# A two-layer graph network on one core: the last, partly filled group of edges is laid out tile by tile and gathered with fewer, fuller gathers

## The chip, the cores and the metric

The program runs on one core of one Trainium2 chip. The metric is device time in microseconds (us), the median of three runs. One more execution was recorded by the hardware profiler; its span, its own time and its rows are what is read below.

Engines in the rows: PE is TensorE (PEld is its weight load), DVE is VectorE, ACT is ScalarE, POOL is GpSimd, SP is SyncE. A "q" behind a name (DVEq, SPq) is the engine's instruction queue: register work, drains and the issuing of transfers.

## The reference, cut to what matters

```python
# x: 6250 x 256, edge_attr: 200000 x 128, src/dst: 200000, sorted by dst
def layer0(x):                       # message passing, MLP, batch norm
    e   = edge_attr @ W_edge + b_edge
    msg = relu(x[src] + e)
    h   = (1 + eps) * x + segment_sum(msg, dst)
    h   = relu(h @ W1 + b1) @ W2 + b2
    return relu(batchnorm(h))
def layer1(h):                       # attention with 4 heads
    z  = h @ W                       # per head
    e  = leaky_relu(es[src] + ed[dst])
    alpha = softmax of e over the edges of one dst
    return segment_sum(alpha * z[src], dst)
x = layernorm(x + layer0(x))
x = layernorm(x + layer1(x))
```

## The kernel before, in words

The 200000 edges, sorted by destination, are padded to 196 groups of 1024 edges: 8 tiles (J = 8) of 128 edges each. In both layers the same loop runs over the groups, as 49 rounds of 4 (RING = 4: four slots u = 0 to 3 in SBUF; group g sits in slot g mod 4 in round i = g div 4). The first round stands ahead of the loop; POOL also has the last round written out behind its loop (`peeled=1`), so that it can know the last group when the program is built. DVE, PE, ACT and SP run the last round inside their loops.

For each group, POOL issues 8 indirect transfers (L404), one for each tile: transfer j fetches, for the 128 partitions, the row of the source node that partition's edge j names. In layer 0 the rows come from x (256 floats, `in_x`), in layer 1 from the table `z_tab` (260 floats). Each adds 16 to the semaphore `rows_in[u]` of its slot. POOL waits ahead of a group until its slot is free (`agg_ready`), and between the fourth and the fifth transfer for the edge products of an earlier group.

Inside a group of 1024, edge number 8p + j lies in partition p, tile j. The last group, 195, holds only 320 edges, 40 partitions of 8; `filled` (L339) says so, and its 8 transfers fetch 40 rows each instead of 128. The other rows of the slot keep what an earlier group left there, and their destination is a node that does not exist.

DVE waits for a group's rows with a count that grows by 128 each round:

```python
dve.wait_ge(layer0.rows_in[u], 16 * J * (i + 1))      # L1167, layer 0, ahead of L1143
dve.wait_ge(L.rows_in[u], 16 * J * (i + 1))           # L841, layer 1, ahead of L842
```

In layer 0 that wait stands first in a group, right behind the previous group's `dve.drain()` (L1164); then DVE adds the bias (L1143), adds PE's edge products (L1148, PE L1020), makes the one-hot matrix (L1154), and adds the window that PE turned two groups ago into the node sums (L1162). In layer 1 DVE makes the one-hot (L909), sums the destination scores (L839), drains (L840), waits for the rows, adds their scores (L842), goes on to the exponent (ACT L799, L802), scales the rows (L954), makes the transposed one-hot of the next group (L873) and adds an earlier window (L863). PE sums a group's rows by destination (L1028 and L685).

Where the edges of a chunk of 448 nodes (14 chunks) are complete at the end of a round, all engines leave the loop, finish these nodes and go back into it. `value_load` reads an integer from SBUF into a register of the engine that asks; DVE does so once for each group already, for the place of the window (L1159, L878), and twice with each chunk (L309).

Between the layers POOL clears the sums (L1337) and fetches the first four groups of layer 1.

Of the kernel before, what the change touches and what calls it, by code (L numbers as in the profile page):

```python
# [22 lines left out]
ALU = mybir.AluOpType  # L23
# [15 lines left out]
GROUP = P * J  # L39
GROUPS = -(-EDGES // GROUP)  # L40
EPAD = GROUPS * GROUP
RING = 4
ROUNDS = GROUPS // RING
PAIRS = J // 2
# [25 lines left out]
def build(nc, t):  # L70
    with ExitStack() as ctx:
# [64 lines left out]
        counts = sb("counts", [P, 1])  # L136
        is_early = sb("is_early", [1, 2, CHUNKS + 1])
        single = sb("single", [1, 1], I32)
        zero_f = sb("zero_f", [P, 1])
        node_ends = sb("node_ends", [1, 2, CHUNKS + 2], I32)  # L140
        fin_stats = sb("fin_stats", [P, TILES, 6])
# [194 lines left out]
                    finish_nodes(c, GROUPS)  # L336
            finish_nodes(CHUNKS - 1, GROUPS)

        def filled(g):  # L339
            return -(-(EDGES - (GROUPS - 1) * GROUP) // J) if isinstance(g, int) and g == GROUPS - 1 else P  # L340

        def last_outputs(eng, first_part, rest, last, c0):

# [6 lines left out]
        def first_round(i):  # L350
            return isinstance(i, int) and i == 0

        def pass_loads(sp, L, layer, fast=False):
            again = int(layer == 1 and not fast)

            def load_ends(i, u, g):

                of_padding = isinstance(g, int) and g == GROUPS
                base = 0 if of_padding else sp.value_load(plan[0:1, 0, bass.ds(g, 1)], min_val=0, max_val=NODES)
                if not (first_round(i) and g < 2):  # L360
                    sp.wait_ge(L.spread_hot, g - 1)
# [12 lines left out]

            def body(i, u, g):
                if layer == 0 and first_round(i):
                    return
                if not first_round(i):
                    sp.wait_ge(L.rows_in[u], 16 * J * (i + again))
                if not (fast and first_round(i)):  # L380
                    sp.dma_start(idx[:, u, :], t["src_idx"][g]).then_inc(L.idx_in[u], 16)
                if layer == 0:
                    sp.wait_ge(L.edge_done, PAIRS * (g - RING + 1))
                    sp.dma_start(edge_in[:, u, :], t["edge_t"][g]).then_inc(L.edge_in[u], 16)
                elif fast:
                    load_ends(i, u, g)
                else:
                    if not first_round(i):
                        sp.wait_ge(L.group_done, g - RING + 1)
                    sp.dma_start(expo[:, u, :], expo_tab[g]).then_inc(L.edge_in[u], 16)  # L390
            rounds(sp, body)
            if layer == 0:
                last_nodes(sp, load_nodes, 0)
            if fast and layer == 1:
                load_ends(ROUNDS, 0, GROUPS)
            if layer == 1:
                lo = (CHUNKS - 1) * CHUNK
                sp.wait_ge(f_half, 1)
                sp.dma_start(t["out"][lo + 2 * SUB:lo + 3 * SUB, :], out_c[0:SUB, 2, :]).then_inc(f_out, 16)
                sp.dma_start(t["out"][lo + 3 * SUB:NODES, :], out_c[0:TAIL - 3 * SUB, 3, :]).then_inc(f_out, 16)  # L400

        def gather(L, table, width, u, count=P, tiles=range(J)):
            for j in tiles:
                nc.gpsimd.indirect_dma_start(  # L404
                    rows[0:count, u, j, 0:width], None, table,
                    bass.IndirectOffsetOnAxis(ap=idx[0:count, u, j:j + 1], axis=0)).then_inc(L.rows_in[u], 16)

        def pass_gathers(pool, L, layer, begun=False):
            table, width = (t["x"], D) if layer == 0 else (z_tab, ROW)
            again = int(layer == 1 and not begun)  # L410

            def body(i, u, g):
                close = layer == 1 and begun
                if not first_round(i):
                    pool.wait_ge(L.agg_ready if close else L.group_done, g - RING + 1 + close)
                    pool.sem_inc(passed, 1)
                pool.wait_ge(L.idx_in[u], 16 * (i + again) + 16)
                if not first_round(i):
                    pool.sem_inc(passed, 1)
                if close:  # L420
                    gather(L, table, width, u, filled(g), range(J // 2))
                    pool.wait_ge(L.edge_done, g)
                    pool.sem_inc(passed, 1)
                    gather(L, table, width, u, filled(g), range(J // 2, J))
                else:
                    gather(L, table, width, u, filled(g))
            rounds(pool, body, begun=begun, peeled=1)

        def turn(pe, L, dst_sem):
# [401 lines left out]
        def pass_vector(dve, L, layer, fast=False):  # L831
            window_base = dve.alloc_register(f"window_base{layer}{fast}")

            def score_edges(i, u, g):

                js = lambda ap: ap.rearrange("p (j h) -> p j h", j=J)
                parts = banks[0][:, 0:J * PARTS * HEADS].rearrange("p (j q h) -> p j h q", j=J, q=PARTS)
                dve.wait_ge(L.edge_done, g + 1)
                dve.tensor_reduce(js(score[:, 2, :]), parts, AX.X, ALU.add)  # L839
                dve.drain()  # L840
                dve.wait_ge(L.rows_in[u], 16 * J * (i + 1))  # L841
                dve.tensor_tensor(js(score[:, 0, :]), js(score[:, 2, :]), rows[:, u, :, D:ROW], ALU.add)  # L842
                dve.tensor_scalar(score[:, 1, :], score[:, 2, :], es_top[:, 0:1], None, ALU.add)
                dve.drain()
                dve.scalar_tensor_tensor(lrelu[:, :, :], score[:, 0:2, :], SLOPE, score[:, 0:2, :], ALU.mult, ALU.max)
                dve.drain()
                dve.tensor_scalar(score[:, 2, :], lrelu[:, 0, :], 0.0, NEG_NEAR, ALU.is_equal, ALU.mult)
                dve.tensor_tensor(score[:, 0, :], lrelu[:, 0, :], lrelu[:, 1, :], ALU.subtract)
                dve.drain()
                dve.tensor_tensor(expo[:, u, :], score[:, 0, :], score[:, 2, :], ALU.add).then_inc(L.scored, 1)  # L850
# [151 lines left out]
        def single0_gathers(pool):  # L1002
            def body(i, u, g):
                pool.wait_ge(layer0.agg_ready, g - RING + 1)
                pool.sem_inc(passed, 1)
                pool.wait_ge(layer0.idx_in[u], 16 * i + 16)
                pool.sem_inc(passed, 1)
                gather(layer0, t["x"], D, u, filled(g), range(J // 2))
                pool.wait_ge(edges_done, g - 1)
                pool.sem_inc(passed, 1)  # L1010
                gather(layer0, t["x"], D, u, filled(g), range(J // 2, J))
            rounds(pool, body, begun=True, peeled=1)

        def single0_matmuls(pe):
# [122 lines left out]
        def single0_vector(dve):  # L1137
# [26 lines left out]
                dve.drain().then_inc(layer0.group_done, 1)  # L1164

            def body(i, u, g):
                dve.wait_ge(layer0.rows_in[u], 16 * J * (i + 1))  # L1167
                add_bias(u)
                dve.drain()
                add_edges(u, g)  # L1170
                make_onehot(u, g)
                if not (first_round(i) and g < 2):
                    add_window((u - 2) % RING, g - 2)
# [47 lines left out]
        def _(sp):  # L1221
# [19 lines left out]
            one_window = sp.value_load(single[0:1, 0:1], min_val=0, max_val=1)  # L1241
            with sp.If(one_window < 1):
                pass_loads(sp, layer0, 0)
            with sp.Else():
                single0_loads(sp)

# [13 lines left out]
            for c in range(4):  # L1260
                load_x(c)
            for u in range(RING):
                sp.wait_ge(layer0.rows_in[u], 16 * J * ROUNDS)
                sp.dma_start(idx[:, u, :], t["src_idx"][u]).then_inc(layer1.idx_in[u], 16)
            for c in range(CHUNKS):
                if c + 4 < CHUNKS:
# [15 lines left out]
            with sp.If(bounded < 1):  # L1282
# [7 lines left out]
                with sp.Fori(0, GROUPS // 2) as i:  # L1290
                    for u in range(2):
                        g = i * 2 + u
                        sp.wait_ge(s_rows[u], 2 * 16 * J * i)
                        sp.dma_start(idx[:, u, :], t["src_idx"][g]).then_inc(s_idx[u], 16)
                        sp.dma_start(idx[:, 2 + u, :], t["dst_idx"][g]).then_inc(s_idx[u], 16)
                    for u in range(2):
                        g = i * 2 + u
# [206 lines left out]
        def _(dve):  # L1504
# [11 lines left out]
            dve.memset(mean_w[:, :], 1.0 / D)  # L1516
            dve.memset(ln_eps[:, :], LN_EPS)
            dve.memset(bn_eps[:, :], BN_EPS)
            dve.memset(acc[:, 0, :], 0.0)

            dve.wait_ge(wz_in, 48)
# [268 lines left out]
```

## Time and profile before

| what | value |
|---|---|
| median of three runs | 4162.72 us (4160.52 to 4165.17) |
| the profiled execution: its own time | 4139.84 us |
| its span, first to last instruction | 4138.0 us |
| POOL busy | 3021.5 us (73% of the span), 3136 gathers among it |
| PE busy | 2910.3 us (70%) |
| DVE busy | 2653.4 us (64%) |
| ACT busy | 746.7 us (18%) |
| DMA engines, mean busy share | about half in every slice of the span |

The profiled execution ran 22.88 us below the median; around its span lie 1.84 us. Busy shares are means over the whole span; they say nothing about the ends of the two passes over the edges, which is where the last group is.

### The profile page before, as it was taken

What the parts mean: (1) busy time and instruction counts of PE and PEld (TensorE: products, weight loads), DVE (VectorE), ACT (ScalarE), POOL (GpSimd) and SP (SyncE); (2) the same over time, 40 slices, a digit from 0 to 9 for tenths busy, and PEclk for the clock granted to TensorE, in tenths of its full rate; (3) what the DMA queues carried; (4) which work ended last, traced back from release to release, by engine and by line L of the source; (5) the groups of instructions that cost most, each with busy time, mean ns of one, the idle gap of its engine ahead of it and who ended that gap; (6) DMA issues with size and microseconds to landing.
All of it is one profiled execution on the core that took longest, in us unless ns stands there. A gap on an engine that the chain in (4) does not pass through costs nothing.

```text
span 4138.0 us, 51303 instructions
## 1 busy us (share of the span) xinstructions
PE 2910.3 (70%) x12812; PEld 2315.1 (56%) x12813; DVE 2653.4 (64%) x4473; ACT 746.7 (18%) x1302; POOL 3021.5 (73%) x3229
## 2 busy tenths in 40 slices
PE   6787788887888888888846666565565665555666
PEld 5666666666666666666634444444444444444444
DVE  6656666656666656666656666666666666666666
ACT  2222222222222222222500000101011011111111
POOL 7777777777777777777377777777777777777675
PEclk9999999999999999999978788878787777787777
DMA  5555555555555555555455555555555555555553
GB/s 181 161 156 157 160 160 157 164 156 163 158 159 164 166 154 165 168 162 154 121 162 157 158 159 160 158 158 158 157 156 153 161 156 154 153 158 156 152 156 115
DMA packets 321267, 650.03 MB, mean 157 GB/s; under 512 B 149823, under 2 KB 170537, under 8 KB 321225
## 3 DMA queue, kind: packets, MB, share of 16 engines
q0 software_dynamic: 150272, 413.00, 34.5%
q1 hardware_dynamic: 164681, 230.37, 17.6%
q10 hardware_dynamic: 6272, 6.19, 0.5%
q8 instruction: 14, 0.23, 0.0%
q14 instruction: 28, 0.23, 0.0%
HBM read 636.22 MB, written 13.08 MB: 157 GB/s over the span
## 4 chain that ended last, share of the span: by engine, by line
PE 22%; POOL 20%; issue 18%; DVE 14%; DMA 12%; DVEq 7%; ACT 4%; SPq 0%; POOLq 0%; ACTq 0%
POOL rows L404 20%; PE psum L1020 11%; DMA rows<-z_tab,idx 8%; DVE rows L1148 6%; DMA rows<-in_x,idx 3%; DVEq L882 3%; DVE rows L1143 3%; PE psum L685 3%; PE psum L1028 2%; ACT rows L1092 2%; DVE hot_t L873 2%; PE psum L1037 1%; DVEq L878 1%; PE psum L1053 1%; PE psum L1061 1%
## 5 line engine op out<-in xcount | busy, mean ns | idle before, releaser
L404 POOL DMA_INDIRECT rows<-z_tab,idx x1568 | 1495.9, 954 | 539.9 <-issue 451.4
L404 POOL DMA_INDIRECT rows<-in_x,idx x1568 | 1490.1, 950 | 482.0 <-issue 434.5
L685 PE MATMUL psum<-rows,onehot 128*128 128x260 f32 x3136 | 1010.2, 493 | 0.0
L685 PEld LDWEIGHTS psum<-rows,onehot 128*128 128x128 f32 x3136 | 792.1, 259 | 183.1
L1020 PE MATMUL psum<-weights,edge_room 128*128 128x256 f32 x3136 | 779.8, 406 | 11.2 <-issue 8.7
L1143 DVE TENSOR_TENSOR rows<-rows,psum 128x2048 f32<-128x2048 f32 x196 | 448.3, 2287 | 525.8 <-DMA rows<-in_x,idx 520.2
L1028 PE MATMUL psum<-rows,onehot 128*128 128x256 f32 x3136 | 708.8, 379 | 0.0
L1020 PEld LDWEIGHTS psum<-weights,edge_room 128*128 128x128 f32 x3136 | 630.7, 206 | 103.3 <-issue 11.6
L1092 ACT ACTIVATE rows<-rows 128x2048 f32<-128x2048 f32 x196 | 374.4, 1910 | 1481.9 <-DVE rows L1148 1481.9
L1028 PEld LDWEIGHTS psum<-rows,onehot 128*128 128x128 f32 x3136 | 595.8, 190 | 81.0
L1148 DVE TENSOR_TENSOR rows<-rows,psum 128x2048 f32<-128x2048 f32 x196 | 448.4, 2288 | 212.0 <-PE psum L1020 197.5
L667 PE MATMUL psum<-ed_win,hot_t 128*128 128x12 bf16 x1576 | 72.0, 172 | 712.7 <-DVE hot_t L873 712.6
L954 DVE TENSOR_TENSOR rows<-rows,psum 128x1024 f32<-128x1024 f32 x392 | 461.1, 1217 | 75.4 <-ACT psum L802 75.4
L667 PEld LDWEIGHTS psum<-ed_win,hot_t 128*128 128x128 bf16 x1576 | 54.5, 100 | 791.7 <-issue 412.1
L1037 PE MATMUL psum<-ident,agg_sb 128*128 128x128 f32 x392 | 90.0, 313 | 358.4 <-ACT agg_sb L1096 319.4
L799 ACT ACTIVATE rows<-expo 128x32 f32<-128x32 f32 x196 | 44.9, 229 | 1607.8 <-DVE expo L850 1607.8
L842 DVE TENSOR_TENSOR score<-score,rows 128x32 f32<-128x32 f32 x196 | 37.9, 194 | 431.0 <-DMA rows<-z_tab,idx 425.8
L909 DVE TENSOR_TENSOR onehot<-dst_off,psum 128x1024 f32<-128x1024 f32 x196 | 239.3, 1221 | 88.9 <-issue 88.8
L1037 PEld LDWEIGHTS psum<-ident,agg_sb 128*128 128x128 f32 x392 | 40.9, 146 | 440.7 <-ACT agg_sb L1096 212.2
L1154 DVE TENSOR_TENSOR onehot<-dst_off,psum 128x1024 f32<-128x1024 f32 x196 | 238.0, 1214 | 0.0
L873 DVE TENSOR_SCALAR hot_t<-dst_t,node_at 128x256 bf16<-128x256 int32 x788 | 237.9, 365 | 0.1
L695 PE MATMUL psum<-ident,agg_sb 128*128 128x128 f32 x392 | 109.5, 374 | 95.5 <-issue 80.7
(145 smaller groups left out, 1589.4 us busy)
## 6 DMA issues: line engine op xcount, KB each, us to landing
dst_t<-in_dst_jp SPq DMA_DIRECT2D x197, 512.0 KB
edge_room<-in_edge_t SPq DMA_DIRECT2D x196, 512.0 KB, 3.8
rows<-in_x,idx POOLq DMA_INDIRECT x1568
rows<-z_tab,idx POOLq DMA_INDIRECT x1568
z_tab<-edge_room SPq DMA_DIRECT2D x14, 455.0 KB, 5.1
idx<-in_src_idx SPq DMA_DIRECT2D x392, 4.0 KB, 1.6
dst_t<-in_x_t SPq DMA_DIRECT2D x14, 448.0 KB, 5.6
rows<-in_x_t SPq DMA_DIRECT2D x14, 448.0 KB, 5.2
```

What stands on the lines that cost most here:

```text
L404: nc.gpsimd.indirect_dma_start(rows[0:count, u, j, 0:width], None, table, bass.IndirectOffsetOnAxis(ap=idx[0:count, u, j:j + 1], axis=0)). ...
L685: last = pe.matmul(banks[4 + u % 2][0:WIN, 0:width], onehot[:, u % 2, j, :], rows[:, u, j, 0:width], start=(j == 0), stop=(j == J - 1))
L873: last = dve.tensor_scalar(hot_t[:, part], dst_t[:, u % 2, part], node_at[:, bass.ds(g, 1)], None, ALU.is_equal)
L909: dve.tensor_tensor(onehot[:, hot, :, :], off.unsqueeze(2).to_broadcast([P, J, WIN]), iota_ps.unsqueeze(1).to_broadcast([P, J, WIN]), ALU. ...
L954: dve.tensor_tensor(z, z, w.unsqueeze(3).to_broadcast([P, J // 2, HEADS, HEAD_D]), ALU.mult).then_inc(L.msg_ready, 1)
L1020: last = pe.matmul(banks[j // 2][:, (j % 2) * D:(j % 2 + 1) * D], edge_in[:, u, j * P:(j + 1) * P], w_edge[:, :], start=True, stop=True)
L1028: last = pe.matmul(banks[4 + u % 2][:, 0:D], onehot[:, u % 2, j, :], rows[:, u, j, 0:D], start=(j == 0), stop=(j == J - 1))
L1037: last = pe.transpose(banks[6 + u % 2][:, k * WIN:(k + 1) * WIN], agg_sb[:, k * P:(k + 1) * P], ident[:, :])
L1092: act.activation(rows[:, u, :, 0:D], rows[:, u, :, 0:D], ACT.Relu).then_inc(layer0.msg_ready, 1)
L1143: dve.tensor_tensor(all_rows, all_rows, bias_turn[(u + 1) % 2].unsqueeze(1).to_broadcast([P, J, D]), ALU.add)
L1148: dve.tensor_tensor(all_rows, all_rows, psum[:, 0:PAIRS, :].rearrange("p b (j d) -> p (b j) d", j=2), ALU.add).then_inc(added, 1)
L1154: dve.tensor_tensor(onehot[:, u % 2, 0:n, :], here.unsqueeze(2).to_broadcast([P, n, WIN]), iota_sum[u % 2].unsqueeze(1).to_broadcast([P, n ...
```

## The change

The last group's 1024 places are filled the other way round: edge number 128j + p lies in partition p, tile j. So its 320 edges fill tiles 0 and 1 and half of tile 2 (`LAST_TILES` = 3). POOL fetches it in both layers with 3 transfers of 128 rows, without the wait in their middle, in place of 8 transfers of 40 rows. The host lays out the four arrays that follow the edges (`src_idx`, `dst_pm`, `dst_jp`, `edge_t`) the same way; a further input, `src_seq`, keeps the old order for a branch that doesn't run with these inputs.

As the last group now adds 48 and not 128 to `rows_in[3]`, the count that DVE waits for in slot 3 no longer follows the formula in the last round. DVE has that round inside its loop, so it now reads the count from a small table in SBUF: one `value_load` ahead of the rows' wait for every group of slot 3 but the first, in both layers (48 + 48). The table is made at the program's start, by two instructions and a drain on DVE.

```diff
+LAST_TILES = -(-(EDGES - (GROUPS - 1) * GROUP) // P)
...
+        rows_due = sb("rows_due", [1, ROUNDS], I32)
...
-        def filled(g):
-            return -(-(EDGES - (GROUPS - 1) * GROUP) // J) if isinstance(g, int) and g == GROUPS - 1 else P
+        def is_last(g):
+            return isinstance(g, int) and g == GROUPS - 1
...
+        def gather_all(L, table, width, u, g):
+
+            gather(L, table, width, u, range(LAST_TILES if is_last(g) else J))
+
+        def rows_here(dve, L, i, u):
+
+            if u == RING - 1 and not first_round(i):
+                due = dve.value_load(rows_due[0:1, bass.ds(i, 1)], min_val=16 * J, max_val=16 * J * ROUNDS)
+                dve.wait_ge(L.rows_in[u], due)
+            else:
+                dve.wait_ge(L.rows_in[u], 16 * J * (i + 1))
...
-                if close:
-                    gather(L, table, width, u, filled(g), range(J // 2))
+                if close and is_last(g):
+                    gather_all(L, table, width, u, g)
+                elif close:
+                    gather(L, table, width, u, range(J // 2))
...
-                dve.wait_ge(L.rows_in[u], 16 * J * (i + 1))
+                rows_here(dve, L, i, u)
                 dve.tensor_tensor(js(score[:, 0, :]), js(score[:, 2, :]), rows[:, u, :, D:ROW], ALU.add)
...
-                gather(layer0, t["x"], D, u, filled(g), range(J // 2))
+                if is_last(g):
+                    gather_all(layer0, t["x"], D, u, g)
+                    return
+                gather(layer0, t["x"], D, u, range(J // 2))
...
             def body(i, u, g):
-                dve.wait_ge(layer0.rows_in[u], 16 * J * (i + 1))
+                rows_here(dve, layer0, i, u)
                 add_bias(u)
...
-                sp.wait_ge(layer0.rows_in[u], 16 * J * ROUNDS)
+                sp.wait_ge(layer0.rows_in[u], 16 * (J * ROUNDS - (J - LAST_TILES) * (u == RING - 1)))
...
+            dve.tensor_scalar(rows_due[:, :], iota_i[0:1, 0:ROUNDS], float(16 * J), float(16 * J), ALU.mult, ALU.add)
+            dve.drain()
+            dve.tensor_scalar(rows_due[:, ROUNDS - 1:], rows_due[:, ROUNDS - 1:], float(16 * (J - LAST_TILES)), None,
+                              ALU.subtract)
...
+    def tiled(a):
+        last = a[EPAD - GROUP:].reshape((J, P) + a.shape[1:]).swapaxes(0, 1).reshape((GROUP,) + a.shape[1:])
+        return np.concatenate([a[:EPAD - GROUP], last])
+    src_q, dst_q, edge_q = (tiled(a) for a in (src_p, dst_p, edge_p))
```

Two places show how the instructions stand. The first is DVE in layer 1, inside the loop, slot 3, from the one-hot (L909 before, L930 now) to the first instruction that needs the gathered rows (L842 before, L863 now); drains are not listed. Before:

```order
L909 TENSOR_TENSOR onehot<-dst_off,psum 128x1024
L838 REGISTER_ALU
L839 TENSOR_REDUCE score<-psum 128x32
L842 TENSOR_TENSOR score<-score,rows 128x32
L843 TENSOR_SCALAR score<-score,es_top 128x32
```

And the same place now, where `rows_due` is the table of counts:

```order
L930 TENSOR_TENSOR onehot<-dst_off,psum 128x1024
L859 REGISTER_ALU
L860 TENSOR_REDUCE score<-psum 128x32
L422 REGISTER_ALU
L422 TENSOR_LOAD rows_due
L422 ISA x2
L863 TENSOR_TENSOR score<-score,rows 128x32
L864 TENSOR_SCALAR score<-score,es_top 128x32
```

Four queue instructions came in between the reduction with its drain and the wait for the rows; nothing else in the loop's body moved.

The second place is DVE in layer 0, slot 3, from the previous group's window (L1162 before, L1186 now) to the addition of the edge products (L1148 before, L1172 now). Before:

```order
L1162 TENSOR_TENSOR acc<-acc,psum 128x2x128
L1143 TENSOR_TENSOR rows<-rows,psum 128x8x256
L1146 REGISTER_ALU
L1148 TENSOR_TENSOR rows<-rows,psum 128x8x256
L1154 ISA
```

And now:

```order
L1186 TENSOR_TENSOR acc<-acc,psum 128x2x128
L422 REGISTER_ALU
L422 TENSOR_LOAD rows_due
L422 ISA x2
L1167 TENSOR_TENSOR rows<-rows,psum 128x8x256
L1170 REGISTER_ALU
L1172 TENSOR_TENSOR rows<-rows,psum 128x8x256
```

Here too the four stand behind a drain (that of the window) and ahead of the wait for the rows.

## Rows read from the trace of the kernel before

**Rows 1.** The page's costliest groups: operation, count, busy us, mean ns, idle before, releaser.

```profile
L404 POOL DMA_INDIRECT rows<-z_tab,idx x1568 | 1495.9, 954 | 539.9 <-issue 451.4
L404 POOL DMA_INDIRECT rows<-in_x,idx x1568 | 1490.1, 950 | 482.0 <-issue 434.5
```

**Rows 2.** Who waited for whom, whole span: us in total, times, longest us.

```profile
POOL rows L404 <- issue: 885.9, 2870, 1.9
DVE rows L1143 <- DMA rows<-in_x,idx: 520.2, 168, 4.0
DVE score L842 <- DMA rows<-z_tab,idx: 425.8, 162, 5.7
...
POOL rows L404 <- PE psum L685: 65.2, 53, 4.3
...
POOL rows L404 <- PE psum L1028: 27.6, 79, 3.9
```

**Rows 3.** Timeline, end of layer 0: start us, us, instruction, [idle before <- releaser].

```profile
1964.47 0.92 POOL L404 DMA_INDIRECT rows<-in_x,idx  x1 [0.30 <-issue]
...
1972.98 0.91 POOL L404 DMA_INDIRECT rows<-in_x,idx  x1 [0.30 <-issue]
...
1975.47 0.42 DVE L1162 TENSOR_TENSOR acc<-acc,psum 128x256 f32 x1
1976.01 2.29 DVE L1143 TENSOR_TENSOR rows<-rows,psum 128x2048 f32<-128x2048 f32 x1
...
1980.61 2.29 DVE L1148 TENSOR_TENSOR rows<-rows,psum 128x2048 f32<-128x2048 f32 x1 [2.32 <-PE psum L1020]
...
1996.19 10.77 POOL L1337 MEMSET acc<- 128x12800 f32 x1 [22.29 <-PE psum L1053]
```

**Rows 4.** Timeline, end of layer 1.

```profile
4103.39 0.92 POOL L404 DMA_INDIRECT rows<-z_tab,idx  x1 [0.30 <-issue]
...
4111.90 0.92 POOL L404 DMA_INDIRECT rows<-z_tab,idx  x1 [0.30 <-issue]
...
4113.86 0.25 DVE L839 TENSOR_REDUCE score<-psum 128x32 f32<-128x96 f32 x1
4114.34 0.19 DVE L842 TENSOR_TENSOR score<-score,rows 128x32 f32<-128x32 f32 x1 [0.24 <-DMA rows<-z_tab,idx]
...
4118.27 1.14 DVE L873 TENSOR_SCALAR hot_t<-dst_t,node_at 128x256 bf16<-128x256 int32 x4
...
4119.10 0.94 ACT L545 COPY weights<-node_x 128x896 f32 x1
...
4119.55 0.35 PE L667 MATMUL psum<-ed_win,hot_t 128*128 128x12 bf16 x8 [0.80 <-DVE hot_t L873]
...
4120.09 1.09 PE L508 MATMUL psum<-ident,weights 128*112 128x128 f32 x8 [0.18 <-ACT weights L545]
```

**Rows 5.** DVE's queue in layer 1, L878: count, duration ns min/median/max, first and last start.

```profile
L878 DVEq FUSED_REGOPS  x340: 46/190/190, 2116.0 to 4124.1; - x170
L878 DVEq TENSOR_LOAD <-plan x196: 299/305/321, 2115.6 to 4123.7; - x196
L878 DVEq SEQ_ASSERT  x196: 23/23/33, 2116.2 to 4124.3; - x196
```

**Rows 6.** Timeline of DVE behind the last chunk that is finished inside the loop.

```profile
4088.07 1.22 DVE L909 TENSOR_TENSOR onehot<-dst_off,psum 128x1024 f32<-128x1024 f32 x1 [1.39 <-issue]
...
4096.55 0.25 DVE L839 TENSOR_REDUCE score<-psum 128x32 f32<-128x96 f32 x1
4096.88 0.19 DVE L842 TENSOR_TENSOR score<-score,rows 128x32 f32<-128x32 f32 x1
```

**Rows 7.** Timeline of DVE, two groups of slot 3: group 55 of layer 1, group 179 of layer 0.

```profile
2645.66 0.19 DVE L842 TENSOR_TENSOR score<-score,rows 128x32 f32<-128x32 f32 x1 [2.04 <-DMA rows<-z_tab,idx]
...
1815.96 2.29 DVE L1143 TENSOR_TENSOR rows<-rows,psum 128x2048 f32<-128x2048 f32 x1 [0.39 <-DMA rows<-in_x,idx]
```

**Rows 8.** Timeline of DVE at the program's start.

```profile
15.68 0.26 DVE L1534 CAST first_f<-node_x 128x196 f32<-128x196 int32 x1 [3.60 <-DMA node_x<-in_dst_pm]
```

More of the change, by code:

```diff
@@ L389, in body @@
                         sp.wait_ge(L.group_done, g - RING + 1)
-                    sp.dma_start(expo[:, u, :], expo_tab[g]).then_inc(L.edge_in[u], 16)
-            rounds(sp, body)
+                    of = expo_tab[g]
+                    if is_last(g):
+                        of = of.rearrange("p c -> (p c)").rearrange("(j p h) -> p j h", p=P, h=HEADS)
+                        sp.dma_start(expo[:, u, :].rearrange("p (j h) -> p j h", j=J), of).then_inc(L.edge_in[u], 16)
+                    else:
+                        sp.dma_start(expo[:, u, :], of).then_inc(L.edge_in[u], 16)
+            rounds(sp, body, peeled=int(layer == 1 and not fast))
             if layer == 0:
@@ L400, in pass_loads, with gather @@
                 sp.dma_start(t["out"][lo + 3 * SUB:NODES, :], out_c[0:TAIL - 3 * SUB, 3, :]).then_inc(f_out, 16)
-        def gather(L, table, width, u, count=P, tiles=range(J)):
+        def gather(L, table, width, u, tiles=range(J)):
             for j in tiles:
                 nc.gpsimd.indirect_dma_start(
-                    rows[0:count, u, j, 0:width], None, table,
-                    bass.IndirectOffsetOnAxis(ap=idx[0:count, u, j:j + 1], axis=0)).then_inc(L.rows_in[u], 16)
+                    rows[:, u, j, 0:width], None, table,
+                    bass.IndirectOffsetOnAxis(ap=idx[:, u, j:j + 1], axis=0)).then_inc(L.rows_in[u], 16)
+        def gather_all(L, table, width, u, g):
[4 more added lines that the diff above has]
+                dve.wait_ge(L.rows_in[u], due)
+            else:
+                dve.wait_ge(L.rows_in[u], 16 * J * (i + 1))
         def pass_gathers(pool, L, layer, begun=False):
@@ L419, in body @@
                     pool.sem_inc(passed, 1)
-                if close:
-                    gather(L, table, width, u, filled(g), range(J // 2))
+                if close and is_last(g):
+                    gather_all(L, table, width, u, g)
+                elif close:
+                    gather(L, table, width, u, range(J // 2))
                     pool.wait_ge(L.edge_done, g)
                     pool.sem_inc(passed, 1)
-                    gather(L, table, width, u, filled(g), range(J // 2, J))
+                    gather(L, table, width, u, range(J // 2, J))
                 else:
-                    gather(L, table, width, u, filled(g))
+                    gather(L, table, width, u)
             rounds(pool, body, begun=begun, peeled=1)
@@ L1007, in body @@
                 pool.sem_inc(passed, 1)
-                gather(layer0, t["x"], D, u, filled(g), range(J // 2))
+                if is_last(g):
+                    gather_all(layer0, t["x"], D, u, g)
+                    return
+                gather(layer0, t["x"], D, u, range(J // 2))
                 pool.wait_ge(edges_done, g - 1)
                 pool.sem_inc(passed, 1)
-                gather(layer0, t["x"], D, u, filled(g), range(J // 2, J))
+                gather(layer0, t["x"], D, u, range(J // 2, J))
             rounds(pool, body, begun=True, peeled=1)
@@ L1243, in _ @@
                 pass_loads(sp, layer0, 0)
+                sp.wait_ge(layer0.rows_in[RING - 1], 16 * J * ROUNDS)
             with sp.Else():
@@ L1293, in _ @@
                         sp.wait_ge(s_rows[u], 2 * 16 * J * i)
-                        sp.dma_start(idx[:, u, :], t["src_idx"][g]).then_inc(s_idx[u], 16)
+                        sp.dma_start(idx[:, u, :], t["src_seq"][g]).then_inc(s_idx[u], 16)
                         sp.dma_start(idx[:, 2 + u, :], t["dst_idx"][g]).then_inc(s_idx[u], 16)
@@ L1760 @@
         "x": x,
-        "src_idx": src_p.reshape(GROUPS, P, J),
+        "src_idx": src_q.reshape(GROUPS, P, J),
+        "src_seq": src_p.reshape(GROUPS, P, J),
         "dst_idx": dst_p.reshape(GROUPS, P, J),
-        "dst_pm": dst_p.reshape(GROUPS, P, J).transpose(1, 0, 2).reshape(P, GROUPS * J),
+        "dst_pm": dst_q.reshape(GROUPS, P, J).transpose(1, 0, 2).reshape(P, GROUPS * J),
         "dst_ext": np.concatenate([end, dst_p, end]).reshape(1, EPAD + 2),
-        "dst_jp": np.concatenate([dst_p, np.full(GROUP, NODES, np.int32)]).reshape(GROUPS + 1, P, J)
+        "dst_jp": np.concatenate([dst_q, np.full(GROUP, NODES, np.int32)]).reshape(GROUPS + 1, P, J)
                     .transpose(0, 2, 1).reshape(GROUPS + 1, 1, GROUP),
@@ L1768 @@
         "last": dst_p[GROUP - 1::GROUP].reshape(1, GROUPS),
-        "edge_t": edge_p.reshape(GROUPS, P, J, EDGE_D).transpose(0, 3, 2, 1).reshape(GROUPS, EDGE_D, GROUP),
+        "edge_t": edge_q.reshape(GROUPS, P, J, EDGE_D).transpose(0, 3, 2, 1).reshape(GROUPS, EDGE_D, GROUP),
         "x_t": by_half(x_t),
```

## The prediction

> **What bounds the kernel now.** I read the page's costliest groups first. The two gather lines of POOL are the largest work that has no other work to hide behind: 1568 gathers in each layer at 950 and 954 ns, with idle time before them that is nearly all "issue" [rows 1]. In the list of waits that issue time is 885.9 us over 2870 gathers, 0.31 us each, so POOL begins a gather every 0.95 + 0.30 = 1.25 us and a group of eight takes it 10.0 us; 196 groups twice make 3930 us of the 4138 us span. Real waits of POOL are few: 27.6 us on PE's sums in layer 0, of which all but one stall of 3.9 us are the usual 0.3 us, and 65.2 us on those of layer 1 [rows 2]. DVE is the engine that waits for POOL: 168 of 196 groups of layer 0 found rows missing, 520.2 us together, and 162 of 196 in layer 1, 425.8 us [rows 2]. So inside the two passes POOL sets the pace, and DVE has about 2.6 us to spare in such a group.
>
> The change touches POOL only in group 195, so the next view is the timeline at the two ends; there the reader is to ask whether anybody waits for that group's rows. In layer 0 its eight gathers run from 1964.47 to 1973.89. DVE takes the rows up at 1976.01, right behind its own window addition, which ends at 1975.47 + 0.42 = 1975.89: no wait for a transfer stands before it. What follows waits too, and for PE: L1148 sits idle for 2.32 us until the edge products are there [rows 3]. Behind the layer, POOL itself waits 22.29 us for the last node product before it may go on [rows 3]. In layer 1 the eight gathers run from 4103.39 to 4112.82, and L842 waits for the rows, but only for 0.24 us [rows 4]. The reason is the same in both: the chunk of nodes finished after group 191 held DVE and PE up while POOL ran ahead, so over the last four groups they are the ones that are late.
>
> **The change, part by part.**
>
> *Fewer gathers.* A gather of 40 rows costs POOL 0.92 us at the ends of its list, against 0.95 for one of 128 rows [rows 1, 3, 4]; the count of gathers matters, not that of rows. Eight at 0.92 + 0.30 were 9.8 us, three at 1.25 are 3.8 us: POOL is done 6.0 us earlier in each layer. Of that the path gets what a consumer waited. In layer 0 that is nothing. In layer 1 it is at most the 0.24 us ahead of L842, less the 0.08 us that always lie there (L839 ends at 4096.80, L842 starts at 4096.88 with no wait [rows 6]): 0.16 us. The wait in the middle of the group that POOL drops costs nothing either, as the gathers before and after it follow at the usual 0.30 us.
>
> *The load of the count.* In every group of slot 3 but the first, DVE's queue now does four things behind a drain and ahead of the rows' wait: compute the address, load, and two register steps. The same form stands at L878: 305 ns for the load, 190 for the step behind it, 46 for the address, 23 for the check [rows 5]; the sum is 0.56 us without the time between them, the lower bound. For the upper one I take DVE's return from the last chunk: ahead of L909 lie 1.39 us in which it waits for nothing, and that place has two such loads behind a drain and two branches [rows 6]; half is 0.70 us. The load here is one and has no branch, but has gaps: I take 0.65 us.
>
> On the Trainium skill's page "DMA: Bandwidth & Descriptors", section "Latency and other measured facts", the floor of a `tensor_load` is about 600 ns. This trace has the instruction at 299 to 321 ns [rows 5], half of it; by the page the sequence would be about 0.86 us as an estimate, and the time below 0.2 us longer.
>
> Where does this hide? In the wait for rows: DVE asks for the count while the transfers still land, so an idle time of w us before that place, 0.1 of which always lies there, costs max(0, 0.75 − w). In layer 1 the 48 groups of slot 3 after the first round wait 2.04 us or more (the least is group 55 [rows 7]), all but group 195, with 0.24 [rows 4]. Most important, the group that precedes each finished chunk is of slot 3, and the stalls of POOL behind those chunks start from it; there, too, DVE waits 2 us or more, so these stalls don't grow. In layer 0, 43 of 48 groups wait 0.88 us or more, and five are short: 7, 123, 163, 179 (0.39 us [rows 7]) and 195 (0.12 us [rows 3]). These five lie where DVE catches up behind a chunk while POOL runs on at full pace; a DVE that is a few tenths of a us later catches up a little later, and POOL doesn't see it. In group 195 the delay goes into the 2.32 us that L1148 waits for PE anyway [rows 3]. Without that cover it would be 0.63 us, and the other four, with 0.50, 0.48, 0.59 and 0.39 us of idle time, 1.0 us more.
>
> So one place is left, group 195 of layer 1. L842 could start 0.08 us behind L839, the load makes it 0.73, and it was 0.24: 0.49 us later, the gathers' 0.16 already counted (0.40 and 0.54 with the bounds). From there the delay goes through the scaling of the rows to L873, whose result PE needs for L667 at 4119.55, 0.35 us long. Next on PE is L508, which starts at 4120.09 because ACT's copy ends at 4120.04 [rows 4]; ACT's copy doesn't depend on group 195. PE is free at 4119.90, so 0.19 us are swallowed, and PE's last sum, and with it the end, moves by 0.49 − 0.19 = 0.30 us (0.21 to 0.35).
>
> *The table and the other edits.* Two small instructions and a drain on DVE at the start, about half a microsecond, lie ahead of a 3.60 us wait for the destinations [rows 8]: nothing. SP's two waits change only in their count. The host's new order changes no instruction's shape.
>
> **Sum.** 4139.84 + 0.30 = 4140.1 us for the profiled execution. The median of the runs shown stands 22.9 us above it; the same step on the median gives 4162.72 + 0.3 = **4163.0 us**. A difference of less than 0.2% (8.3 us) is about what a measurement of this kernel can't tell from none, so the forecast is: no change.
>
> **The rivals.**
>
> *The ends are gather-bound after all (faster).* POOL's list is the longest work in the trace [rows 1], and if rows arrived last at both ends, ten gathers less would give 2 × 6.0 = 12 us: 4150.7. Against it stand the 0.12 us without a wait and the 0.24 us with one. It would take the runs that are timed to have POOL later against DVE than the profile by over 2 us in the last four groups; the median's 0.5% over 40 us of catching up is 0.2 us. 5 in 100.
>
> *The loads lie open (slower).* If DVE had no time to spare in slot 3, 96 loads of 0.65 us would add 62 us: 4225. The place that decides is the group before each finished chunk of layer 1: if the wait for rows there were under 0.65 us, each of the 13 stalls behind the chunks finished inside the loop would start later, and 13 × 0.65 = 8.5 us would just pass the 0.2%. For it speaks that the load stands behind a drain, where nothing runs beside it; against it that these waits are 2 us and more. 5 in 100, near 4172.
>
> *Transfers land otherwise.* Arrays lie elsewhere in memory. The last gather of layer 1 leaves POOL at 4112.82 and its rows are used at 4114.34 [rows 4], so a landing takes some 1.5 us. Inside the passes POOL's pace hides that, but each of the 13 stalls and the two ends sees it. A landing a third longer or shorter, 0.5 us, is 15 × 0.5 = 7.5 us, 4155.5 or 4170.5, still inside 0.2%; 6 in 100 for more, half on each side.
>
> **How the numbers follow.** The forecast has 84 in 100, all within 0.2%. Faster by more: 5 + 3 = 8. Slower by more: 5 + 3 = 8. The range takes the forecast with the landing's 7 us on either side, 4156 to 4170. The bounds of the load's price move the sum by 0.1 us, the five short waits of layer 0, if nothing covered them, by 1.7 us, both well inside it.
>
> **What would show it.** Right: three gathers on POOL for group 195 and the same pace before; in slot 3 one more load of about 305 ns in DVE's queue, while the wait for rows ends when it ended; L1143 of group 195 about 0.65 us behind its place, L1148 of it unmoved; L842 of group 195 some 0.7 us behind L839 with no wait for a transfer; POOL's waits on PE in layer 1 still near 65 us. Wrong: L1148 or PE's last sum starting microseconds earlier (the first rival), stalls of POOL that grew by half a microsecond each (the second), or waits for rows longer or shorter throughout (the third).

## The result and the profile after

The changed kernel takes 4175.35 us (median of 7 runs, 4172.23 to 4178.75); the kernel before, in 7 runs beside it, 4162.0. The ratio is 1.0035 with a 95% interval of 1.0025 to 1.0045: slower, outside the range that was forecast. The profiled execution took 4178.09 us, its span is 4176.0 us, 38.0 more than the span before. That is more than the 13.35 us between the medians, as the profiled execution of the kernel before (4139.84 us) was quicker than all seven that were timed (4156.64 us and more).

The page's costliest groups are read first again (columns as in [rows 1]). The gathers of the changed kernel:

```profile
L411 POOL DMA_INDIRECT rows<-z_tab,idx x1563 | 1502.1, 961 | 544.9 <-issue 446.7
L411 POOL DMA_INDIRECT rows<-in_x,idx x1563 | 1504.8, 963 | 481.9 <-issue 430.4
```

There are five fewer in each layer, and yet POOL is busy for longer: one takes 963 and 961 ns where it took 950 and 954 [rows 1]. The reader is to do one product here: 13 ns × 1563 = 20.3 us in layer 0, 7 ns × 1563 = 10.9 us in layer 1, 31.2 of the 38.0 us together. Not all of it will turn out to belong to the change.

The waits of the changed kernel answer to [rows 2]:

```profile
POOL rows L411 <- issue: 877.1, 2842, 1.9
DVE rows L1167 <- DMA rows<-in_x,idx: 538.5, 167, 4.5
DVE score L863 <- DMA rows<-z_tab,idx: 440.5, 159, 4.7
POOL rows L411 <- PE psum L706: 74.3, 63, 5.2
...
POOL rows L411 <- PE psum L1052: 22.5, 57, 5.5
```

Issue is 0.31 us a gather, as before. DVE waits longer for rows in both layers (538.5 against 520.2 us, 440.5 against 425.8 [rows 2]): whoever depends on POOL gets rows later. POOL's own waits for PE's sums are 74.3 against 65.2 us in layer 1 and 22.5 against 27.6 in layer 0. The 9.1 us more in layer 1 look like the prediction's sign of its second rival, the stalls that grow by half a microsecond each. They aren't: in later profiles (e1_before_again, e1_after_again, described below) the kernel before waits 76.2 us there and the changed one 72.7, so the 65.2 us were a low value of one execution.

How early this begins is seen in the timeline, 60 us into the program, among the first groups of layer 0. Before:

```profile
60.13 0.95 POOL L404 DMA_INDIRECT rows<-in_x,idx  x1 [0.30 <-issue]
61.38 0.95 POOL L404 DMA_INDIRECT rows<-in_x,idx  x1 [0.30 <-issue]
62.63 0.94 POOL L404 DMA_INDIRECT rows<-in_x,idx  x1 [0.30 <-issue]
```

The changed kernel in the same stretch:

```profile
60.04 0.96 POOL L411 DMA_INDIRECT rows<-in_x,idx  x1 [0.30 <-issue]
61.30 0.96 POOL L411 DMA_INDIRECT rows<-in_x,idx  x1 [0.30 <-issue]
62.56 0.96 POOL L411 DMA_INDIRECT rows<-in_x,idx  x1 [0.30 <-PE psum L1044]
```

The instructions are the same, the interval is 1.26 in place of 1.25 us, and the group that was changed comes 1.9 ms later. So the pace differs from the first groups on, long before anything that was edited on POOL has run. The page "Perfetto Trace Analysis" of the Trainium skill, section "DMA Instruction — SWDGE (GPSIMD)", says that the profiler ends such an instruction when the last of GpSimd's processors has written its descriptors, and not when the data has moved. By that reading what grew is GpSimd's own work; it agrees with the trace insofar as the last gather's rows were used 1.5 us behind its end [rows 4].

The end of layer 0 answers to [rows 3] (timeline of the changed kernel):

```profile
1985.03 0.96 POOL L411 DMA_INDIRECT rows<-in_x,idx  x1 [0.30 <-issue]
...
1987.56 0.96 POOL L411 DMA_INDIRECT rows<-in_x,idx  x1 [0.30 <-issue]
...
1993.72 0.42 DVE L1186 TENSOR_TENSOR acc<-acc,psum 128x256 f32 x1
1994.95 2.29 DVE L1167 TENSOR_TENSOR rows<-rows,psum 128x2048 f32<-128x2048 f32 x1 [0.81 <-issue]
1998.86 2.29 DVE L1172 TENSOR_TENSOR rows<-rows,psum 128x2048 f32<-128x2048 f32 x1 [1.62 <-PE psum L1044]
...
2014.44 10.77 POOL L1362 MEMSET acc<- 128x12800 f32 x1 [25.92 <-PE psum L1077]
```

From the window addition to the addition of the edge products it is 1998.86 − 1993.72 = 5.14 us; before it was 1980.61 − 1975.47 = 5.14. From there to POOL's clearing it is 15.58 us in both. The load of the count has gone into PE's wait, which fell from 2.32 to 1.62 us, and the gathers that were dropped into POOL's.

The end of layer 1 answers to [rows 4] (timeline of the changed kernel):

```profile
4140.04 0.96 POOL L411 DMA_INDIRECT rows<-z_tab,idx  x1 [0.31 <-issue]
...
4142.56 0.96 POOL L411 DMA_INDIRECT rows<-z_tab,idx  x1 [0.30 <-issue]
...
4150.76 0.25 DVE L860 TENSOR_REDUCE score<-psum 128x32 f32<-128x96 f32 x1
4151.79 0.19 DVE L863 TENSOR_TENSOR score<-score,rows 128x32 f32<-128x32 f32 x1 [0.78 <-issue]
...
4155.71 0.94 ACT L566 COPY weights<-node_x 128x896 f32 x1
...
4157.00 0.35 PE L688 MATMUL psum<-ed_win,hot_t 128*128 128x12 bf16 x8 [1.64 <-DVE hot_t L894]
4157.44 1.06 PE L529 MATMUL psum<-ident,weights 128*112 128x128 f32 x8
...
4158.66 3.67 PE L706 MATMUL psum<-rows,onehot 128*128 128x260 f32 x16
```

L863 follows its reduction by 1.03 us where it was 0.48: 0.55 later, and nobody waits for rows. The load itself (lines, DVE's queue; duration in ns min/median/max) answers to [rows 5]:

```profile
L422 DVEq TENSOR_LOAD <-rows_due x96: 300/305/332, 92.3 to 4151.1; - x96
```

Of the two groups in [rows 7], group 55 of layer 1 is idle for 3.27 us ahead of its rows and group 179 of layer 0 for 0.82 us, little more than the load takes, and the table at the start has vanished ahead of a wait of 4.93 us, as [rows 8] let expect.

### The profile page after: what moved, and what is told of

The parts are those of the page before. It is cut to its first block, busy times and chain, and to the rows that moved or that the text cites. A ratio compares the mean times of both kernels' runs of the same rounds, so it can differ in the third digit from the quotient of the medians.

```text
span 4176.0 us, 51678 instructions
## 1 busy us (share of the span) xinstructions
PE 2915.7 (70%) x12812; PEld 2319.0 (56%) x12813; DVE 2651.1 (63%) x4475; ACT 746.0 (18%) x1302; POOL 3043.5 (73%) x3219
## 4 chain that ended last, share of the span: by engine, by line
PE 21%; POOL 20%; issue 19%; DVE 15%; DMA 13%; DVEq 8%; ACT 4%; SPq 0%; POOLq 0%; ACTq 0%
POOL rows L411 20%; PE psum L1044 11%; DMA rows<-z_tab,idx 8%; DVE rows L1172 6%; DMA rows<-in_x,idx 4%; DVEq L903 3%; DVE rows L1167 3%; PE psum L706 3%; PE psum L1052 2%; DVE hot_t L894 2%; ACT rows L1116 2%; DVEq L899 1%; PE psum L1061 1%; PE psum L1085 1%; PE psum L1077 1%
## 5 line engine op out<-in xcount | busy, mean ns | idle before, releaser
L1167 DVE TENSOR_TENSOR rows<-rows,psum 128x2048 f32<-128x2048 f32 x196 | 448.4, 2288 | 545.6 <-DMA rows<-in_x,idx 538.5
L1172 DVE TENSOR_TENSOR rows<-rows,psum 128x2048 f32<-128x2048 f32 x196 | 448.4, 2288 | 208.7 <-PE psum L1044 193.3
L863 DVE TENSOR_TENSOR score<-score,rows 128x32 f32<-128x32 f32 x196 | 38.1, 194 | 445.2 <-DMA rows<-z_tab,idx 440.5
L930 DVE TENSOR_TENSOR onehot<-dst_off,psum 128x1024 f32<-128x1024 f32 x196 | 239.3, 1221 | 92.0 <-issue 91.8
```

Source lines behind the costliest of these rows:

```text
L930: dve.tensor_tensor(onehot[:, hot, :, :], off.unsqueeze(2).to_broadcast([P, J, WIN]), iota_ps.unsqueeze(1).to_broadcast([P, J, WIN]), ALU. ...
L1167: dve.tensor_tensor(all_rows, all_rows, bias_turn[(u + 1) % 2].unsqueeze(1).to_broadcast([P, J, D]), ALU.add)
L1172: dve.tensor_tensor(all_rows, all_rows, psum[:, 0:PAIRS, :].rearrange("p b (j d) -> p (b j) d", j=2), ALU.add).then_inc(added, 1)
```

## The experiments

Ratios are to the kernel before, run on the same chip beside them, with 95% intervals. "950/954" is the mean duration in ns of a gather in layer 0 and layer 1, from the page's costliest groups. The expected texts go by medians, which lie up to 4 ns lower: 946/953 for the kernel before and 960/960 for the changed one in their first profiles.

**Is it the program, and is it the loads?** Four runs: both kernels again; the kernel before with table and loads; the kernel before with the further input.

```diff
 # e1_before_again, e1_after_again: no edit
 # e1_loads_alone: the kernel before, with
+        rows_due = sb("rows_due", [1, ROUNDS], I32)
-                dve.wait_ge(L.rows_in[u], 16 * J * (i + 1))
+                rows_here(dve, L, i, u)       # both layers; every count is 16 * J * (i + 1)
 # e1_extra_input: the kernel before, with
+        "src_seq": src_p.reshape(GROUPS, P, J),
```

> The kernel before, unchanged, once more. In the first two traces every gather of POOL took another time: 946 and 953 ns (layer 0, layer 1) before, 960 and 960 ns after. Theory A (the pace of a gather is a matter of the single execution): ratio 1.000, and the gathers here stand at other levels than 946 and 953, so that 7 ns x 1568 = 11 us come or go per layer. Theory B (the pace belongs to the program, the change slowed it): again 946 and 953 ns and 4140 us in the profiled execution. Rival (the loads cost the time, the pace is chance): ratio 1.000, any pace.

> The changed kernel, unchanged, once more. If the difference belongs to the program: ratio 1.0025 to 1.0045 again. Theory B: the gathers at 960 ns again in both layers. Theory A: another level, and the profiled execution differs from 4178 us by the gathers' difference. Rival (loads): POOL's stalls in layer 1 again near 67 us against 60 before, whatever the pace.

> The kernel before with the table of counts and its 96 loads alone: eight gathers of 40 rows for the last group, the old order of edges, no further input. Rival (loads cost the time): slower by about 13 us, ratio 1.003, with POOL's stalls grown. Theories A and B (pace; loads hidden but for 0.3 us): ratio 1.000, at most 1.0005, if the pace is not moved by the table's place in SBUF or by the longer program of DVE.

> The kernel before with the further input src_seq alone (read only in the branch that doesn't run), so that the arrays behind it lie elsewhere in memory. Theory B with the place in memory as the cause: gathers near 960 ns and ratio 1.003. Theory A and the rival: ratio 1.000.

Measured: the kernel before 0.9999 (0.9989 to 1.0008), the changed one 1.0040 (1.0026 to 1.0055), the loads alone 1.0002 (0.9992 to 1.0012), the input alone 0.9995 (0.9986 to 1.0005). The loads' rows show the pace of before:

```profile
L405 POOL DMA_INDIRECT rows<-z_tab,idx x1568 | 1496.7, 955 | 550.7 <-issue 447.0
L405 POOL DMA_INDIRECT rows<-in_x,idx x1568 | 1490.2, 950 | 480.9 <-issue 434.1
```

So the loss belongs to the program, as Theory B has it; Theory A, as the whole explanation, and the rival fell: 96 loads and an input cost nothing that is measured. Theory B missed in one thing: the profiled execution of the kernel before didn't come back at 946/953 and 4140 us, but at 949/957 (means 953/957) and 4162.05 us. So one part of the 13 ns is chance: the gathers of one and the same program differ by some 0.3% between profiled executions. Both kernels have now been profiled twice. The quicker two stand at 950/954 (before) and 960/958 (changed), the slower two at 953/957 and 963/961: either way the difference is 10 and 4 ns. The two kernels can also be told apart within one profile: in the kernel before a gather of layer 1 is the longer one, in the changed kernel one of layer 0.

**Is it the gathers of 40 rows that are missing?** In the kernel before, the rows of the last group's eight gathers are set to 128 in some places; count, order and waits stay.

```diff
-                gather(layer0, t["x"], D, u, filled(g), range(J // 2))
+                gather(layer0, t["x"], D, u, P, range(J // 2))
 # and its second half; so too the two of layer 1, and those in the loops that don't run
 # e2_full_rows: all of them          e2_short_unrun: all that run
 # e2_short_layer0: those of layer 1  e2_short_layer1: those of layer 0
```

> The kernel before, in which the last group's eight gathers fetch all 128 rows instead of 40, in every branch; order of the edges, count of gathers and waits as before. Left out: nothing (more padding rows are fetched). Theory State (the time of a gather depends on what the short gathers that ran leave behind) and theory Form (it depends on whether the program holds a gather of 40 rows at all): a gather takes 957 to 960 ns in both layers, the time is 1.003 to 1.005 of before. Rival Order (the new order of the last edges or the three gathers themselves make the pace): 946 and 953 ns as before, 0.999 to 1.001.

> As full_rows in the code that runs; the 40-row gathers are left only in the two loops that this input does not run. Theory State: 957 to 960 ns in both layers, 1.003 to 1.005. Theory Form: 946 and 953 ns, 0.999 to 1.001. Rival Order: 946 and 953 ns.

> The eight short gathers stay in layer 0's last group and are full in layer 1. Theory State: the pace changes at the end of layer 0, so layer 1 differs from layer 0, and one layer at least is not at 957; if the state survives from one execution to the next, layer 0 is away from 957 too; time between 0.998 and 1.005. Theory Form and rival Order: 946 and 953 ns, 0.999 to 1.001.

> The eight short gathers are full in layer 0 and stay short in layer 1's last group. Theory State: no change of pace between the layers; both at 957 to 960 ns (1.003 to 1.005) if the state starts afresh with each execution, both at another pace if it survives from the execution before. Theory Form and rival Order: 946 and 953 ns, 0.999 to 1.001.

Measured: full rows 1.0051 (1.0034 to 1.0068), 960/958; short ones only where nothing runs 1.0051 (1.0035 to 1.0068), 961/958; short in layer 0 alone 1.0045 (1.0031 to 1.006); short in layer 1 alone 0.9998 (0.9988 to 1.0008). Padding rows that were not fetched before made the whole loss, without three gathers, without loads and in the old order. The last two decide where. Short in layer 0 alone:

```profile
L404 POOL DMA_INDIRECT rows<-z_tab,idx x1568 | 1502.4, 958 | 549.4 <-issue 451.0
L404 POOL DMA_INDIRECT rows<-in_x,idx x1568 | 1505.2, 960 | 483.2 <-issue 433.5
```

Short in layer 1 alone:

```profile
L404 POOL DMA_INDIRECT rows<-z_tab,idx x1568 | 1497.9, 955 | 548.0 <-issue 441.8
L404 POOL DMA_INDIRECT rows<-in_x,idx x1568 | 1490.3, 950 | 478.9 <-issue 436.5
```

Gathers at the very end of the program give layer 0, which ran 2 ms earlier, its pace; gathers at the end of layer 0 do nothing for the layer behind them. Theory Form and rival Order fell. Theory State missed in the run with layer 0 short, where it expected layer 1 to differ from layer 0 (the median is 957 ns in both); it stays only in the form in which what ran last sets the pace of a whole execution.

**All eight, or the last one?**

```diff
 # all gathers of 128 rows, but in layer 1's last group
 # e3_last_one_short: only the eighth has 40     e3_last_one_full: the first seven have 40
 # e3_text_last: none; at the end of GpSimd's program
+            with pool.If(bounded < 1):
+                gather(layer1, z_tab, ROW, RING - 1, filled(GROUPS - 1), range(1))
 # e3_after_short_last: the changed kernel, with
-            gather(L, table, width, u, range(LAST_TILES if is_last(g) else J))
+            gather(L, table, width, u, range(LAST_TILES - 1 if is_last(g) else J))
+            if is_last(g):
+                gather(L, table, width, u, range(LAST_TILES - 1, LAST_TILES), (EDGES - 1) % P + 1)   # 64 rows
```

> The kernel before with full gathers everywhere but for the very last gather that runs (eighth of the last group in layer 1), which stays at 40 rows. Theory Last (the pace of all gathers is set by the last gather that ran in the execution before): 946 to 949 ns in layer 0 and 953 to 957 in layer 1, 0.999 to 1.001 of before. Rival Count (it takes all eight short ones, or each adds its share): 956 to 959 in layer 0, 1.0035 to 1.005. Rival Text (the last gather in the program's text, run or not): as theory Last.

> The first seven gathers of layer 1's last group at 40 rows, the very last at 128, all others full. Theory Last and rival Text: 957 to 960 ns in both layers, 1.003 to 1.006. Rival Count: 946 to 950 and 953 to 957, 0.999 to 1.001.

> Full gathers everywhere in the code that runs and in the unrun loops; one gather of 40 rows is added at the end of GpSimd's program behind a branch that this input does not take. Rival Text: 946 to 949 and 953 to 957, 0.999 to 1.001. Theory Last and rival Count: 957 to 960 in both, 1.003 to 1.006.

> The changed kernel, with the third gather of the last group at the 64 rows that hold edges instead of 128, in both layers; loads, order of the edges and three gathers as in the changed kernel. Theory Last: layer 0 back at 946 to 949 ns and layer 1 at 953 to 957, so 0.999 to 1.001 of before. If the pace depends on 40 rows in particular or on eight gathers: 957 to 960 in both, 1.0035 to 1.0045. Rival Text: as theory Last.

Measured: the last alone short 1.0005 (0.9995 to 1.0014), the last alone full 1.0046 (1.0029 to 1.0063), the text alone 1.0054 (1.0037 to 1.007). One instruction of 3136 decides; rivals Count and Text fell. The end of the first (timeline of POOL) and its two groups on the page:

```profile
4119.29 0.95 POOL L404 DMA_INDIRECT rows<-z_tab,idx  x1 [0.30 <-issue]
4120.54 0.93 POOL L404 DMA_INDIRECT rows<-z_tab,idx  x1 [0.30 <-issue]
```

```profile
L404 POOL DMA_INDIRECT rows<-z_tab,idx x1568 | 1496.2, 954 | 552.0 <-issue 445.1
L404 POOL DMA_INDIRECT rows<-in_x,idx x1568 | 1490.7, 951 | 479.5 <-issue 436.2
```

And of the second, where the last row is the one full gather behind seven short ones:

```profile
4144.42 0.90 POOL L404 DMA_INDIRECT rows<-z_tab,idx  x1 [0.30 <-issue]
4145.62 0.99 POOL L404 DMA_INDIRECT rows<-z_tab,idx  x1 [0.30 <-issue]
```

```profile
L404 POOL DMA_INDIRECT rows<-z_tab,idx x1568 | 1504.7, 960 | 547.8 <-issue 451.6
L404 POOL DMA_INDIRECT rows<-in_x,idx x1568 | 1509.8, 963 | 480.3 <-issue 431.3
```

The fourth run missed what theory Last expected: with 64 rows in its last gather the changed kernel stays at 1.0043 (1.0026 to 1.006), 961/958. So the last gather decides, but not by being short.

A rival that no expected text names is the total of the rows fetched in an execution. The runs so far settle it for divisibility by 64: all other gathers have 128 rows, so only the short ones count. The kernel before has 16 of 40 rows, 640, which 64 divides, and is quick; with the last alone full there are seven of 40, 280, which 64 doesn't divide, and it is slow.

**Which numbers of rows?**

```diff
 # e4_last_48, e4_last_72, e5_last_32: as e3_last_one_short, with 48, 72, 32 rows
 # e4_after_72, e5_after_96: as e3_after_short_last, with
-                gather(L, table, width, u, range(LAST_TILES - 1, LAST_TILES), (EDGES - 1) % P + 1)
+                gather(L, table, width, u, range(LAST_TILES - 1, LAST_TILES), 72)       # or 96
 # e5_after_memset: the changed kernel, behind its last gather
+            nc.gpsimd.memset(short_end[0:40, :], 0.0)
```

> The kernel before with full gathers everywhere but for the very last one that runs, which takes 48 rows. Rule Few (a last gather of few rows gives the short times): 946 to 949 ns in layer 0 and 953 to 957 in layer 1, 0.999 to 1.001. Rule Remainder (a number of rows that 16 does not divide, as 40, gives them): 957 to 960 in both, 1.003 to 1.006.

> As last_48 with 72 rows in the very last gather. Rule Few: 957 to 960 ns in both layers, 1.003 to 1.006. Rule Remainder: 946 to 949 and 953 to 957, 0.999 to 1.001.

> The changed kernel with 72 rows (64 with edges, 8 of padding) in the third gather of the last group, in both layers. Rule Few: 957 to 960 ns in both layers, 1.0035 to 1.0045 of before. Rule Remainder: 946 to 949 and 953 to 957, 0.999 to 1.001; the loads and the tail then stand alone against before, as forecast for the change (+0.3 us).

> The kernel before with full gathers everywhere but for the very last one that runs, which takes 32 rows. Left out: the rows of 8 edges in layer 1, which keep what the buffer held. Rule 64 (only a last gather whose rows 64 divides gives the long times): 946 to 949 ns in layer 0 and 953 to 957 in layer 1, 0.999 to 1.001 of before. Rule 32, or Rule Power of two: 957 to 960 in both, 1.003 to 1.006.

> The changed kernel with 96 rows (64 with edges, 32 of padding) in the third gather of the last group. Rule 64 and Rule Power of two: 946 to 949 and 953 to 957, 0.999 to 1.001. Rule 32: 957 to 960 in both, 1.0035 to 1.0045.

> The changed kernel, three gathers of 128 rows, with one more instruction at the end of GpSimd's program: a memset of one column of 40 partitions in a tile that nothing reads. If any last instruction of GpSimd with such a number of partitions sets the pace: 946 to 949 and 953 to 957, 0.999 to 1.001. If only a gather does: 957 to 960 in both, 1.0035 to 1.0045.

| last gather that runs | kernel | ns, layer 0/1 | ratio |
|---|---|---|---|
| 32 rows | last_32 | 953/957 | 1.0004 (0.9994 to 1.0013) |
| 48 rows | last_48 | 952/955 | 0.9998 (0.9989 to 1.0008) |
| 72 rows | last_72 | 951/956 | 1.0001 (0.9991 to 1.0011) |
| 72 rows | after_72 | 951/956 | 0.9995 (0.9985 to 1.0004) |
| 96 rows | after_96 | 951/955 | 0.9996 (0.9986 to 1.0005) |
| 128 rows, then a memset | after_memset | 961/958 | 1.0045 (1.0028 to 1.0062) |

Both rules of the first three fell: 48 and 72 rows give the short times alike. Rule 64 is the one left, and it is no more than a description of seven cases: of the numbers tried, 32, 40, 48, 72 and 96 give the pace of before, 64 and 128 the slower one. A power of two is not the mark (32), nor a multiple of 32 (32, 96). The memset at the end changes nothing; it takes a gather. The changed kernel with 72 rows in place of 128 in one gather of each layer:

```profile
L411 POOL DMA_INDIRECT rows<-z_tab,idx x1563 | 1493.5, 956 | 546.5 <-issue 449.2
L411 POOL DMA_INDIRECT rows<-in_x,idx x1563 | 1486.7, 951 | 478.7 <-issue 435.1
```

It has all of the change, its loads too, and its time is that of the kernel before; neither it nor the one with 96 rows beats that kernel measurably.

## Why the prediction was wrong, point by point

**The step that failed** is "three gathers on POOL for group 195 and the same pace before", with the sentence that POOL's pace is 0.95 + 0.30 us. The sum took a gather of 128 rows at its price in the trace of before and never asked whether the change could alter that price for all the others. What the runs showed in its place: a gather takes 10 ns more in layer 0 and 4 ns more in layer 1 when the last one of the program has 128 rows instead of 40. POOL sets the pace of both passes, so this is 10 × 1563 + 4 × 1563 = 22 us by the profiles; on the clock the changed kernel and the seven others with this pace lost 0.35 to 0.54%, 14.5 to 22 us of 4150. None of the rivals named it: they put losses at DVE's loads and at the landing of rows. No row of before could have shown it, since that kernel has only one last gather.

**The path was read rightly.** POOL is what both passes wait for; that is why so small a change of its pace is seen at all, and why 167 and 159 of 196 groups still wait for rows.

**The ends.** In layer 0 the dropped gathers and the load gave and cost nothing, as worked out. In layer 1, 0.55 us instead of 0.49 between reduction and L863; PE's last sum began 4158.66 − 4150.76 = 7.90 us behind the reduction, before 4121.34 − 4113.86 = 7.48, so 0.42 later instead of 0.30: the load is 0.05 dearer, and ACT's copy, which was to swallow 0.19 us, ended at 4156.65, ahead of PE's need. The prediction moved the program's end by the same step as this sum; from the reduction to the end of the span it is 25.24 us where it was 24.14, 1.10 more. Of the 0.68 us that came in behind the sum, 0.40 lie ahead of one reciprocal on DVE (L621, idle for 0.48 us; the same one before, L600, for 0.08); why is open. All this is far below the loss. The first rival's ground was judged by one execution, although it didn't decide here: in the second profile of the kernel before, L842 came 2.65 us behind its reduction, so rows were awaited at the end there.

**The loads.** All kernels with the load show 1.02 or 1.03 us at that place; without it and without a wait it is 0.33 us [rows 6]. So the sequence costs 0.70 us, the upper end of the prediction's 0.56 to 0.70 and not the 0.65 that was taken. Elsewhere it is hidden: 1.0002 with the loads alone. The Trainium skill's page "DMA: Bandwidth & Descriptors", section "Latency and other measured facts", has a floor of about 600 ns for a `tensor_load`; here all 96 take 300 to 332.

**Landing and memory places.** The further input alone gave 0.9995: not the cause.

**What stays open.** How the last gather reaches the others. They run before it, so within one execution it can't act on them. GpSimd may keep something from one execution of a kernel to the next; that is not shown. The order in which executions of different kernels followed one another isn't on record, and no run was arranged so that an execution follows one of another kernel. Nor is it excluded that the number reaches the other gathers by another way, through how the program is built or loaded; a short gather in text that doesn't run (e2_short_unrun, e3_text_last) didn't do it. If something is kept, it is not taken up at once: 3135 full gathers run at the quick pace with the last alone short, so full ones don't undo it, and short gathers at the end of layer 0 still left layer 1 slow. It would have to be taken up only when a program starts or ends. Numbers of rows between 96 and 128 were not tried.

## What to carry to other kernels

Where one engine's list of equal instructions sets the pace, compare the duration of one of them first, before and after, also far from the edit: 1% of it is more than all that happens at the ends. Do so with more than one profile of each kernel, as one and the same kernel differed here by 22 us between two (4139.84 and 4162.05). If a kernel gathers by indirect transfers on GpSimd all along, try the number of rows of the very last one; here each of the five numbers tried that 64 doesn't divide kept or restored the quick pace, worth 0.35 to 0.5%. An edit that tidies up a remainder can be tested by restoring the remainder alone.

## What the runs showed of the hardware

The duration of a gather depends on one that runs at the program's end: 950 to 953 ns in layer 0 when that has 32, 40, 48, 72 or 96 rows, 960 to 963 when it has 64 or 128; in layer 1 954 to 957 and 958 to 961. Rows of 1024 and 1040 bytes differ by 3 to 5 ns at the first pace; at the second the wider ones are no longer the slower. And the gathers of one and the same kernel differ from execution to execution by some 0.3% (950/954 against 953/957), which not all of GpSimd's work does: the clearing of the sums takes 10.76 or 10.77 us in every profile.
